# Edits to one core's attention and expert block: router product, denominators, order of pieces

## The chip, the cores and the metric

One core of a Trainium2 chip runs the whole kernel. The metric is the device time of one execution in microseconds (us); lower is better. Work is shared by TensorE (PE; PEld is its weight load), VectorE (DVE), ScalarE (ACT), GpSimd (POOL) and the DMA engines, whose transfers are nearly all issued by SyncE (SP) in the order of its program.

## The reference

```python
def attn(x, wq, wk, wv, wo):        # x: 4 x 1024 x 512, 16 heads of 32
    xq, xk, xv = (x @ w.T for w in (wq, wk, wv))              # split in heads
    scores = einsum('bqhd,bkhd->bhqk', xq, xk)                # not scaled
    probs = softmax(scores, axis=-1)
    return einsum('bhqk,bkhd->bqhd', probs, xv) @ wo.T

def ffn(x, A, B, Wr, br):           # 8 experts of rank 64
    logits = x @ Wr.T + br
    probs = softmax(logits)
    h = einsum('nd,erd->ner', x, A)
    y = einsum('ner,eor->neo', h, B) / 64
    return y[argmax(probs)] * max(probs)                      # the chosen expert alone

x = layernorm(x + attn(x, ...))
x = layernorm(x + ffn(x, ...))
```

## The kernel before

**Slots and halves.** A slot `s` (32 of them: 4 batches of 8 pairs of heads) is one pair of heads of one batch. It is cut into 32 halves (`HALVES`). In each half TensorE writes one 128x512 tile of scores (`score`, L902), ACT takes its exponential into `P` (`exp`, L999), TensorE writes one 128x512 tile for the maxima of the slot after (`max_item`, L892), and DVE reduces that one (L1134). Every second half closes a pair of tiles: POOL adds the new 128x1024 block of `P` to a running sum (`add`, L655 and L658), which is the softmax denominator, and TensorE multiplies the blocks with `V` (`out_block`, L914). In the first eight slots and the last (`tail`), the last two blocks are summed by TensorE and not by POOL.

**Everything else rides along.** The projections, the output product and the experts are pieces which `PLAN` hands to slots and which the loop below it spreads over the halves by `COST`. Such a piece is `qk` (a tile of q or k, L755), `v`, `o` (output product, L799), or, for each tile of 128 tokens, the chain `t1` (transpose, L815), `lg` (router logits, L826), `h` (all experts' first product), `t2` (transpose of what the mask left, L843), `z` (second product). A float32 product is made of three passes over a high and a low part, both rounded: high by high, high by low, low by high (`one_of_three`, 12 matmuls for 512 rows). `lg` does the same with 8 matmuls, as one pass has the high and the low part of the router's weights side by side (16 columns) and the other has the high part alone (8 columns).

**Order.** Each engine's program is written out by loops over the halves, so each engine takes its work strictly in that order. PSUM has two banks `w` for the long pieces and three banks `mx` (`NMX`) that maxima, `den`, `t1`, `t2` and `lg` take in turns: whoever takes a bank first waits until DVE has read what was there three turns earlier. For `t1` and `t2` the high part is copied by ACT (L1032, L1038), and the low part by DVE (`yT_low`, L1161; `hmT_low`, L1166), and this last read frees the bank. In DVE's loop these low parts of the half before stand ahead of the maxima of the current half.

**Denominators.** In half `den_at(s)` of a slot TensorE turns the sum of slot s-1 into denominators (`den`, L866). DVE copies them (L1182), SP spreads them over partitions by four small DMAs (L547), DVE takes the reciprocal (L1193), SP stores it (L552) and loads it back broadcast (L557), and POOL multiplies the attention output by it (`normalise`, L690). The halves of these steps are counted from `den_at`: +1, +7, +8, +9 and +13.

**Split weights and split x.** During batch 0, the high and low parts of `A` and `B` are made by ACT and POOL from a 1 MB load (`load_raw_ab`, L447) and stored as 2 MB (`store_ab`, L451), at halves counted from `SPLIT_AT`. The split parts of x of batches 2 and 3 are stored and loaded again (`again_x`, L439). A `qk` tile goes through the single buffer `split` to DRAM (`store_qk`, L508), and ACT cannot write the next one (`hi_part`, L1008) until that store has landed. At the start of a slot, TensorE's first score waits for the maxima rows (`load_max`, L538).

**The closing part.** After the last slot, `CLOSING` gives the order of the rest of batch 3: the last denominators, eight `o` tiles, and then t1, lg, h, t2, z of eight tiles with seven banks.

## Time and profile before

| | us |
|---|---|
| median of 3 runs | 1566.73 (1564.13 to 1570.22) |
| profiled execution: its own time | 1566.73 |
| its span, first to last instruction | 1564.6 |

| engine | busy us | share of the span |
|---|---|---|
| PE | 1474.6 | 94% |
| PEld | 918.5 | 59% |
| DVE | 982.4 | 63% |
| ACT | 784.0 | 50% |
| POOL | 1153.1 | 74% |

The table is to be read from the engine that has no slack: where an engine is busy for nearly the whole span, any work put on it lengthens the span, and so does any wait of it. Work on the other engines counts only through the waits that it causes. Slots are told apart by time: slot 5 begins near 251 us, slot 9 near 431, slot 16 near 764, and the closing part near 1476.

### The profile page before, as it was taken

Reading aid. Unit: us, or ns where it says so; the run is one execution under the profiler, and the core shown is the slowest. Engines: PE = TensorE matmul, PEld = TensorE weight load, DVE = VectorE, ACT = ScalarE, POOL = GpSimd, SP = SyncE. Lnnn points to the kernel's source line nnn. Section 1 sums busy time; section 2 is a strip of 40 time slices with the busy share of each in tenths; the row PEclk is TensorE's granted clock in tenths of the full one; section 3 lists DMA queues with packets and bytes.
Section 4 is the critical chain, followed back from the end, with each engine's and each line's share of the span. In section 5 each row is a group of like instructions: output and inputs, shape, how many; then the busy total and the mean of one; then the engine's idle time right before and its main releaser. Section 6 shows DMA issues by size and latency. Waiting matters only on the chain.

```text
span 1564.6 us, 21281 instructions
## 1 busy us (share of the span) xinstructions
PE 1474.6 (94%) x7160; PEld 918.5 (59%) x7160; DVE 982.4 (63%) x1850; ACT 784.0 (50%) x1430; POOL 1153.1 (74%) x655
## 2 busy tenths in 40 slices
PE   6999999888999999999999999999999999999997
PEld 5755556555645666666555666666654555665376
DVE  5756766554566667566557667666556667774664
ACT  3455665544545445455445555445544545555332
POOL 0377879766878879777879887878887888898411
PEclk9999999998999999899999999999999999999999
DMA  6455645555154434245533434234534112220001
GB/s 208 111 150 158 206 115 183 149 182 156 39 171 132 134 94 116 79 133 185 168 113 110 142 101 142 63 102 132 188 101 151 42 33 62 54 57 22 21 1 54
DMA packets 81851, 178.34 MB, mean 114 GB/s; under 512 B 19392, under 2 KB 26576, under 8 KB 80080
## 3 DMA queue, kind: packets, MB, share of 16 engines
q1 hardware_dynamic: 80352, 175.40, 37.9%
q8 instruction: 57, 0.93, 0.3%
q0 software_dynamic: 336, 1.07, 0.2%
q10 hardware_dynamic: 1056, 0.52, 0.1%
q14 instruction: 50, 0.41, 0.1%
HBM read 119.30 MB, written 56.88 MB: 113 GB/s over the span
## 4 chain that ended last, share of the span: by engine, by line
PE 75%; DVE 7%; issue 7%; POOL 5%; DMA 3%; ACT 2%; SPq 1%; ACTq 0%; POOLq 0%; DVEq 0%
PE w L755 22%; PE pv L914 14%; PE sc L902 12%; PE mx L892 12%; PE w L799 5%; POOL Psum L658 3%; DVE mxc L1134 3%; PE mx L866 3%; DMA qk_parts<-split 1%; PE mx L755 1%; PE w L807 1%; ACT P L999 1%; DMA den_parts<-spread_s 1%; DVE stats L1223 1%; POOL attT_f L690 1%
## 5 line engine op out<-in xcount | busy, mean ns | idle before, releaser
L1134 DVE TENSOR_REDUCE mxc<-mx 128x1 f32<-128x512 f32 x1024 | 686.6, 687 | 438.2 <-PE mx L892 435.2
L999 ACT ACTIVATE P<-sc 128x512 f32<-128x512 f32 x1024 | 603.2, 598 | 520.5 <-PE sc L902 501.0
L658 POOL TENSOR_TENSOR Psum<-Psum,P 128x1024 f32<-128x1024 f32 x290 | 683.8, 2383 | 40.5 <-ACT P L999 38.5
L902 PE MATMUL sc<-stack 98*128 98x512 f32 x1024 | 466.1, 457 | 19.8 <-ACT P L999 13.0
L892 PE MATMUL mx<-stack 96*128 96x512 f32 x1024 | 411.5, 407 | 15.9 <-DVE turned L1166 7.8
L902 PEld LDWEIGHTS sc<-stack 98*128 98x128 f32 x1024 | 195.3, 191 | 114.6 <-issue 38.9
L914 PE MATMUL pv<-P,V 128*32 128x512 f32 x2048 | 262.5, 632 | 0.0
L892 PEld LDWEIGHTS mx<-stack 96*128 96x128 f32 x1024 | 197.4, 193 | 94.2 <-issue 27.7
L655 POOL TENSOR_TENSOR Psum<-P 128x1024 f32<-128x1024 f32 x50 | 118.9, 2392 | 151.0 <-ACT P L999 112.1
L755 PE MATMUL w<-xT_s,wqk_s 128*128 128x512 f32 x504 | 163.9, 417 | 13.6 <-DVE xT_s L1150 13.6
L914 PEld LDWEIGHTS pv<-P,V 128*32 128x32 f32 x2048 | 59.6, 114 | 140.3 <-issue 114.7
L755 PEld LDWEIGHTS w<-xT_s,wqk_s 128*128 128x128 f32 x504 | 96.2, 196 | 59.3 <-issue 39.1
L658 POOL TENSOR_TENSOR wqk_s_f<-wqk_s_f,P 128x1024 f32<-128x1024 f32 x41 | 97.3, 2396 | 9.8 <-ACT P L999 9.4
L799 PE MATMUL w<-wo_s,attT_f 128*128 128x512 f32 x198 | 102.4, 599 | 0.0
L755 PE MATMUL w<-wb,turned 128*128 128x512 f32 x312 | 99.0, 405 | 2.0 <-issue 1.6
L755 PE MATMUL w<-wide,turned 128*128 128x512 f32 x312 | 100.5, 408 | 0.0
L690 POOL TENSOR_TENSOR attT_f<-pv_s,den_s 64x512 f32<-64x512 f32 x62 | 81.0, 1307 | 24.2 <-issue 11.4
L755 PE MATMUL w<-wide,xT_s 128*128 128x512 f32 x288 | 85.2, 402 | 0.0
L755 PEld LDWEIGHTS w<-wide,turned 128*128 128x128 f32 x312 | 59.1, 193 | 28.4 <-issue 15.8
L755 PEld LDWEIGHTS w<-wb,turned 128*128 128x128 f32 x312 | 57.4, 190 | 30.3 <-issue 17.9
L658 POOL TENSOR_TENSOR wo_s<-wo_s,P 128x1024 f32<-128x1024 f32 x30 | 70.5, 2378 | 2.4 <-ACT P L999 2.2
L667 POOL TENSOR_TENSOR ve<-mv,eps_s 128x2 f32<-128x2 f32 (+1 forms) x33 | 6.5, 197 | 84.5 <-DVE mv L1230 84.4
(172 smaller groups left out, 1276.4 us busy)
## 6 DMA issues: line engine op xcount, KB each, us to landing
stack<-qk_parts SPq DMA_DIRECT2D x186, 256.0 KB, 4.7
qk_parts<-split SPq DMA_DIRECT2D x56, 512.0 KB, 3.4
wqk_s<-wqk_parts SPq DMA_DIRECT2D x40, 512.0 KB, 4.7
den_s<-den_parts SPq DMA_DIRECT2D x124, 64.0 KB, 2.0
xT_s_f<-xT SPq DMA_DIRECT2D x6, 1024.0 KB, 6.8
r_f<-x SPq DMA_DIRECT2D x3, 2048.0 KB, 9.7
wide<-a_parts SPq DMA_DIRECT2D x3, 2048.0 KB, 9.5
out<-r_f SPq DMA_DIRECT2D x12, 512.0 KB, 3.4
```

What stands on the lines that cost most here:

```text
L655: pool.tensor_tensor(sums(s)[:, i, :], P[:, (unit - 2) % NP, :], P[:, unit % NP, :], ALU.add).then_inc(add_done, 1)
L658: pool.tensor_tensor(sums(s)[:, i, :], sums(s)[:, i, :], P[:, unit % NP, :], ALU.add).then_inc(add_done, 1)
L690: pool.tensor_tensor(attT[64 * (p % 2):64 * (p % 2) + 64, p // 2, 512 * c:512 * c + 512], pv_s[64 * c:64 * c + 64, s % 2, :], den_s[64 * c ...
L755: return pe.matmul(bank, weights[i], moving[j], start=(c == 0), stop=(c == PASSES * KT - 1))
L799: done = pe.matmul(bank[:, :], attT[:, kt, 128 * t:128 * t + 128], wo_s[:, kt, :], start=(kt == 0 or only), stop=(kt == KT - 1))
L807: done = pe.matmul(bank[:, :], attT[:, kt, 128 * t:128 * t + 128], wo_s[:, kt, :], start=(kt == 0), stop=(kt == KT - 2))
L866: done = pe.matmul(bank[at:at + HD, :], ones[:, :], block[:, 512 * c:512 * c + 512], start=(n == 0), stop=(n == tail(s)))
L892: pe.matmul(bank[:, :], stack(q, i)[0:3 * HD, 1, 128 * qb:128 * qb + 128], stack(q, i)[0:3 * HD, 0, 512 * c:512 * c + 512], start=True, st ...
L902: pe.matmul(sc[c][:, :], stack(s, i)[0:KS, 0, 128 * kb:128 * kb + 128], stack(s, i)[0:KS, 1, 512 * c:512 * c + 512], start=True, stop=True ...
L914: done = pe.matmul(pv[at:at + HD, :], V[:, kb, HD * head:HD * head + HD], P[:, (UNITS * s + 2 * kb + i) % NP, 512 * c:512 * c + 512], star ...
L999: act.activation(P[:, unit % NP, 512 * c:512 * c + 512], sc[c][:, :], ACT.Exp).then_inc(exp_done, 1)
L1134: dve.tensor_reduce(mxc[:, q % 2, at:at + 1], BANK["max", g][:, :], AX.X, ALU.max).then_inc(mx_done, 1)
```

## The change

It changes the following places, none of which changes what is computed:

- `lg` takes 12 matmuls of 8 columns in place of 8 of 16 and 8 columns in turn; the router's weights lie as two blocks; the logits take one addition on DVE in place of two.
- The low part of the router's weights is made once by DVE, not by POOL.
- In DVE's loop `yT_low` and `hmT_low` come behind the maxima of the half, with the other pieces.
- `den_at` is 3 and not 6 after the slots with a `tail`; the steps after it are at +1, +3, +3, +4 and +8.
- `expert_pieces` places the `qk` tiles of the next batch otherwise between the experts' pieces; 13 and not 14 of them, and 3 and not 2 in the slot that follows.
- In slots 15 and 23 pieces spread over all 32 halves, where they ended at half 27 before; `again_x` comes 4 halves later.
- `B` is split 16 halves earlier, and both split stores come 10 halves earlier after the start of their split.
- `CLOSING` has all `o` tiles ahead of the first `t1`.

```diff
--- before.py
+++ after.py
@@ -75,17 +75,17 @@
         fill = list(fill)
-        some = [(1, 1), (2, 0), (1, 1), (1, 0), (1, 0), (0, 0), (1, 0), (1, 1), (1, 1), (1, 0)] if fill else [(0, 0)] * (KB + 2)
-
-        def take(n, part):
-            return [fill.pop(0) for _ in range(some[n][part])]
+        some = (2, 2, 2, 1, 1, 0, 1, 2, 1, 1) if fill else (0,) * (KB + 2)
+
+        def take(n):
+            return [fill.pop(0) for _ in range(some[n])]
         at = KB * b
-        pieces = take(0, 0) + [("t1", at)] + take(0, 1) + [("lg", at)] + take(1, 0) + [("h", at), ("t1", at + 1)]
+        pieces = [("t1", at)] + take(0) + [("lg", at), ("h", at), ("t1", at + 1)] + take(1)
         for t in range(KB):
             pieces += ([("z", at + t - 1)] if t else []) + [("t2", at + t)]
-            pieces += ([("lg", at + t + 1)] if t + 1 < KB else []) + take(t + 2, 0)
-            pieces += ([("h", at + t + 1)] if t + 1 < KB else []) + take(t + 2, 1) + ([("t1", at + t + 2)] if t + 2 < KB else [])
+            pieces += ([("lg", at + t + 1)] if t + 1 < KB else []) + take(t + 2)
+            pieces += ([("h", at + t + 1)] if t + 1 < KB else []) + ([("t1", at + t + 2)] if t + 2 < KB else [])
         return pieces + fill + [("z", at + KB - 1)]
@@ -118,12 +118,12 @@
             PLAN[at + 1] = outputs[first:6 + first]
-            fill = qks(batch + 1, 0, 14) if not final else []
+            fill = qks(batch + 1, 0, 13) if not final else []
             for n, pieces in enumerate(spread(outputs[6 + first:] + expert_pieces(batch - 1, fill), [1] * 5)):
...
             if not final:
-                TO[at + 7], FROM[at + PAIRS] = 27, 8
-            PLAN[at + 7] = tiles("part", 0, 0, 6) if final else qks(batch + 1, 14, 2) + tiles("v", batch + 1, 0, 4)
+                FROM[at + PAIRS] = 8
+            PLAN[at + 7] = tiles("part", 0, 0, 6) if final else qks(batch + 1, 13, 3) + tiles("v", batch + 1, 0, 4)
@@ -169,10 +169,10 @@
         if batch > 1:
-            AGAIN_X[HALVES * PAIRS * batch - 4] = batch
-
-
-    SPLIT_AT, WR_AT = {"a": HALVES * 4, "b": HALVES * 5 + 24}, HALVES * 2 + 20
+            AGAIN_X[HALVES * PAIRS * batch] = batch
+
+
+    SPLIT_AT, WR_AT = {"a": HALVES * 4, "b": HALVES * 5 + 8}, HALVES * 2 + 20
@@ -206,7 +206,7 @@
-        return 6 if tail(s - 1) else 11 if second(s) != second(s - 1) or s % PAIRS == 2 else 3
+        return 11 if not tail(s - 1) and (second(s) != second(s - 1) or s % PAIRS == 2) else 3
@@ -241,9 +241,8 @@
     FIRST = KB * (B - 1)
-    CLOSING = [("part", KB - 2), ("den", LAST), ("part", KB - 1)] + [("o", FIRST + t) for t in range(5)]
-    CLOSING += [("t1", FIRST), ("o", FIRST + 5), ("lg", FIRST), ("o", FIRST + 6), ("h", FIRST), ("t1", FIRST + 1), ("o", FIRST + 7)]
-    CLOSING += [("lg", FIRST + 1)]
+    CLOSING = [("part", KB - 2), ("den", LAST), ("part", KB - 1)] + [("o", FIRST + t) for t in range(KB)]
+    CLOSING += [("t1", FIRST), ("lg", FIRST), ("h", FIRST), ("t1", FIRST + 1), ("lg", FIRST + 1)]
     for t in range(KB):
...
@@ -402,7 +401,7 @@
         def norm_half(s):
-            return HALVES * (s + 2) + 4 if s and s % PAIRS == 0 else den_half(s) + 13
+            return HALVES * (s + 2) + 4 if s and s % PAIRS == 0 else den_half(s) + 8
@@ -604,7 +603,7 @@
                         load_raw_ab(n)
-                    if half == place + 34:
+                    if half == place + 24:
                         store_ab(n)
@@ -616,7 +615,7 @@
                     load_res(b)
-                for after, job in ((1, spread_den), (8, store_rec), (9, load_rden)):
+                for after, job in ((1, spread_den), (3, store_rec), (4, load_rden)):
                     if s and h == den_at(s) + after:
...
@@ -716,9 +715,6 @@
                     x_low(*X_LOW[half])
-                if half == WR_AT + 1:
-                    pool.wait_ge(wr_hi, 1)
-                    pool.tensor_tensor(wr_s[:, :, 1, :], wr_f[:, :, 1, :], wr_s[:, :, 0, :].bitcast(f32), ALU.subtract).then_inc(wr_lo, 1)
                 for n, place in enumerate(SPLIT_AT.values()):
@@ -816,16 +812,12 @@
             def lg(n, _, bank):
-
                 pe.wait_ge(yT_done, n + 1)
...
                     pe.wait_ge(wr_lo, 1)
-                for kt in range(KT):
-                    for i in range(2):
-                        columns = (2 - i) * E
-                        done = pe.matmul(bank[:, 0:columns], yT[:, i, 128 * kt:128 * kt + 128],
-                                         wr_s[:, kt, :, :].rearrange("p a e -> p (a e)")[:, 0:columns],
-                                         start=(kt == 0 and i == 0), stop=(kt == KT - 1 and i == 1))
+                for c in range(PASSES * KT):
+                    kt, at = c // PASSES, slice(128 * (c // PASSES), 128 * (c // PASSES) + 128)
+                    done = one_of_three(bank[:, 0:E], [yT[:, i, at] for i in range(2)], [wr_s[:, i, kt, :] for i in range(2)], c)
                 done.then_inc(lg_ready, 1)
@@ -1098,7 +1090,7 @@
                     act.wait_ge(tail_loaded, 32)
-                    act.activation(wr_s[:, :, 0, :], wr_f[:, :, 1, :], ACT.Copy).then_inc(wr_hi, 1)
+                    act.activation(wr_s[:, 0, :, :], wr_f[:, 1, :, :], ACT.Copy).then_inc(wr_hi, 1)
                 for n, place in enumerate(SPLIT_AT.values()):
@@ -1258,19 +1250,17 @@
                     dve.wait_ge(tail_loaded, 32)
-                dve.tensor_tensor(lpart[:, :], bank[:, E:2 * E], br_s[:, :], ALU.add).then_inc(bias_done, 1)
-                dve.wait_ge(bias_done, 2 * n + 1)
-                dve.tensor_tensor(bank[:, 2 * E:3 * E], bank[:, 0:E], lpart[:, :], ALU.add).then_inc(bias_done, 1)
-                dve.wait_ge(bias_done, 2 * n + 2)
+                dve.tensor_tensor(bank[:, E:2 * E], bank[:, 0:E], br_s[:, :], ALU.add).then_inc(bias_done, 1)
+                dve.wait_ge(bias_done, n + 1)
                 if n:
                     dve.wait_ge(lexp_done, n)
-                dve.tensor_copy(logits[:, :], bank[:, 2 * E:3 * E])
-                dve.tensor_reduce(nlmax[:, :], bank[:, 2 * E:3 * E], AX.X, ALU.max, negate=True).then_inc(lmax_done, 1)
-                dve.tensor_reduce(lmax[:, :], bank[:, 2 * E:3 * E], AX.X, ALU.max).then_inc(lmax_done, 1)
+                dve.tensor_copy(logits[:, :], bank[:, E:2 * E])
+                dve.tensor_reduce(nlmax[:, :], bank[:, E:2 * E], AX.X, ALU.max, negate=True).then_inc(lmax_done, 1)
+                dve.tensor_reduce(lmax[:, :], bank[:, E:2 * E], AX.X, ALU.max).then_inc(lmax_done, 1)
                 dve.wait_ge(lmax_done, 2 * n + 2)
...
                     dve.wait_ge(hm_done, n)
-                dve.scalar_tensor_tensor(out=eq[:, :], in0=bank[:, 2 * E:3 * E], scalar=lmax[:, :], in1=rank[:, :],
+                dve.scalar_tensor_tensor(out=eq[:, :], in0=bank[:, E:2 * E], scalar=lmax[:, :], in1=rank[:, :],
                                          op0=ALU.is_ge, op1=ALU.mult).then_inc(eq_done, 1)
@@ -1323,17 +1313,15 @@
                 s, h = divmod(half, HALVES)
-                for kind, n in ENDS.get(half - 1, ()):
-                    if kind == "t1":
-                        yT_low(n, BANK[kind, n])
-                    elif kind == "t2":
-                        hmT_low(n, BANK[kind, n])
                 for g in ITEMS[half]:
...
                     x_low_passed(*X_LOW[half])
+                if half == WR_AT + 1:
+                    dve.wait_ge(wr_hi, 1)
+                    dve.tensor_tensor(wr_s[:, 1, :, :], wr_f[:, 1, :, :], wr_s[:, 0, :, :].bitcast(f32), ALU.subtract).then_inc(wr_lo, 1)
                 for kind, n in ENDS.get(half - 1, ()):
@@ -1344,15 +1332,19 @@
                         add_experts(n, bank)
+                    elif kind == "t1":
+                        yT_low(n, bank)
                     elif kind == "lg":
...
                         masked(n, bank)
+                    elif kind == "t2":
+                        hmT_low(n, bank)
                 if s and h == den_at(s):
...
                     inverse_sum(n)
-                if s and h == den_at(s) + 7:
+                if s and h == den_at(s) + 3:
                     reciprocal(s - 1)
```

The order of three places, before and after. Lines after are 8 lower at most places, as the new program is shorter.

SP's queue from the last third of slot 4 to the start of slot 5, before (`qk_parts` is the store of a qk tile, `wqk_s` a weight load, `mrow` the maxima rows for the next slot):

```order
L508 DMA qk_parts<-split 128x2x512 x2
L477 DMA wqk_s<-wqk_parts 128x1024
L538 DMA stack<-mrow 1x8x128 x4
L514 DMA stack<-qk_parts 32x2x1024 x3
L508 DMA qk_parts<-split 128x2x512
L451 DMA a_parts<-r 128x4096
L547 DMA spread_s<-den_s 32x1x16 x4
L508 DMA qk_parts<-split 128x2x512
```

The same stretch after:

```order
L450 DMA a_parts<-r 128x4096
L507 DMA qk_parts<-split 128x2x512
L476 DMA wqk_s<-wqk_parts 128x1024
L537 DMA stack<-mrow 1x8x128 x4
L513 DMA stack<-qk_parts 32x2x1024 x3
L446 DMA r_f<-bT 128x4x512
L507 DMA qk_parts<-split 128x2x512
L546 DMA spread_s<-den_s 32x1x16 x4
```

The 2 MB store `a_parts` stood behind a qk store, early in slot 5; now it stands ahead of one, and ahead of a weight load and the maxima rows of slot 5. The load of `bT` (`r_f<-bT`) has come from later in slot 5 to its start, ahead of the qk store there. `b_parts` moves likewise, from slot 6 ahead of its maxima rows to the start of slot 6 ahead of a qk store.

DVE in slot 12, before, from the end of an expert tile (L1250, L1223) past the low part of `t2` (L1166) to the router logits (`mx0` to `mx2` are the three banks):

```order
L1229 BN_AGGR mv<-stats 128x2
L1230 BN_AGGR mv<-stats 128x2
L1166 SCALAR_TENSOR_TENSOR turned<-mx1,turned 128x512
L1134 TENSOR_REDUCE mxc<-mx2 128x1
L1134 TENSOR_REDUCE mxc<-mx1 128x1
L1261 TENSOR_TENSOR lpart<-mx0,br_s 128x8
L1263 TENSOR_TENSOR mx0<-mx0,lpart 128x8
```

A like place after:

```order
L1221 BN_AGGR mv<-stats 128x2
L1222 BN_AGGR mv<-stats 128x2
L1126 TENSOR_REDUCE mxc<-mx2 128x1
L1158 SCALAR_TENSOR_TENSOR turned<-mx1,turned 128x512
L1126 TENSOR_REDUCE mxc<-mx1 128x1
L1253 TENSOR_TENSOR mx0<-mx0,br_s 128x8
L1257 COPY logits<-mx0 128x8
```

The low part was ahead of the first of the two maxima and is now between them, and one addition is gone behind it. (The places of other tiles differ in which piece stands before; a low part follows the maxima of its half everywhere.)

TensorE in the closing part, before, from the first `o` tiles (L799) to the router product of the first tile (L826):

```order
L799 MATMUL sc<-wo_s,attT_f 128x512 x2
L799 MATMUL w<-wo_s,attT_f 128x512 x2
L815 MATMUL mx<-ident,xT_s_f 128x128 x4
L799 MATMUL mx<-wo_s,attT_f 128x512
L826 MATMUL mx<-wr_s,turned 128x16
L826 MATMUL mx<-wr_s,turned 128x8
L826 MATMUL mx<-wr_s,turned 128x16
```

And after, to the router product of the second tile:

```order
L795 MATMUL mx<-wo_s,attT_f 128x512
L795 MATMUL sc<-wo_s,attT_f 128x512 x2
L795 MATMUL w<-wo_s,attT_f 128x512 x2
L795 MATMUL mx<-wo_s,attT_f 128x512 x3
L811 MATMUL sc<-ident,xT_s_f 128x128 x4
L751 MATMUL sc<-wr_s,turned 128x8 x12
L751 MATMUL w<-wide,turned 128x512 x12
L811 MATMUL w<-ident,xT_s_f 128x128 x4
L751 MATMUL mx<-wr_s,turned 128x8 x12
```

Before, the first transpose (L815) and the first router product were between `o` tiles; after, eight `o` tiles come first. A router product is now 12 matmuls of 8 columns.

## Rows read from the trace of the kernel before

**Rows 1.** Page, part 1: each engine's busy time, share of the span, instructions
```profile
PE 1474.6 (94%) x7160; PEld 918.5 (59%) x7160; DVE 982.4 (63%) x1850; ACT 784.0 (50%) x1430; POOL 1153.1 (74%) x655
```

**Rows 2.** Waits of TensorE: who waited for whom, us in total, times, longest
```profile
PE sc L902 <- ACT P L999: 13.0, 6, 6.8
PE mx L866 <- POOL Psum L658: 10.9, 6, 2.8
PE mx L892 <- DVE turned L1166: 7.8, 11, 0.9
PE sc L902 <- DMA stack<-mrow: 5.9, 2, 5.4
PE mx L826 <- DVE turned L1166: 4.3, 4, 1.6
PE mx L826 <- DVE turned L1161: 3.4, 3, 1.7
```

**Rows 3.** Groups by line and form: busy us, mean ns, idle before
```profile
L1134 DVE TENSOR_REDUCE mxc<-mx 128x1 f32<-128x512 f32 x1024 | 686.6, 687 | 438.2 <-PE mx L892 435.2
L1263 DVE TENSOR_TENSOR mx<-mx,lpart 128x8 f32<-128x8 f32 x28 | 4.9, 174 | 1.0
```

**Rows 4.** Timeline, slot 12: start, us, engine, line, tiles, [idle before <-releaser]
```profile
583.63 0.97 PEld L826 LDWEIGHTS mx<-wr_s,turned 128*128 128x128 f32 x8 [0.31 <-DVE mxc L1134]
585.17 0.66 DVE L1166 SCALAR_TENSOR_TENSOR turned<-mx,turned 128x512 fp32r<-128x512 f32 x1
585.88 0.50 PE L892 MATMUL mx<-stack 96*128 96x512 f32 x1 [0.86 <-DVE turned L1166]
```

**Rows 5.** Timeline, slots 4 and 5: qk stores, ACT's use of split
```profile
242.99 0.38 SPq L508 DMA_DIRECT2D qk_parts<-split  x1
249.95 0.60 ACT L1008 ACTIVATE split<-w 128x512 fp32r<-128x512 f32 x1
```

**Rows 6.** Timeline, slots 5 and 7: loads, then stalls of ACT and TensorE
```profile
274.89 0.40 SPq L447 DMA_DIRECT2D r_f<-bT  x1
282.70 0.60 ACT L1008 ACTIVATE split<-w 128x512 fp32r<-128x512 f32 x1 [4.94 <-DMA qk_parts<-split]
283.83 0.59 PE L902 MATMUL sc<-stack 98*128 98x512 f32 x1 [4.39 <-ACT P L999]
...
361.28 0.40 SPq L462 DMA_DIRECT2D r_f<-x  x1
373.13 0.79 PE L902 MATMUL sc<-stack 98*128 98x512 f32 x1 [6.83 <-ACT P L999]
```

**Rows 7.** Landing of the store issued at 361.7: count, KB, us to landing
```profile
qk_parts<-split SPq DMA_DIRECT2D x1, 512.0 KB, 10.2
```

**Rows 8.** Timeline, slot 9: from the denominator's copy to its reciprocal
```profile
435.65 0.69 DVE L1182 COPY den_s<-mx 128x512 f32<-128x512 f32 x1 [2.88 <-PE mx L866]
447.81 0.25 DVE L1193 RECIPROCAL spread_s<-spread_s 128x16 f32<-128x16 f32 x1 [0.75 <-DMA spread_s<-den_s]
```

**Rows 9.** Timeline, closing part: first gates and adds, one later projection
```profile
1490.70 0.68 DVE L1241 TENSOR_TENSOR xT_s_f<-mx,xT_s_f 128x512 f32<-128x512 f32 x1
1490.94 1.03 PE L826 MATMUL mx<-wr_s,turned 128*128 128x16 f32 x8 [1.06 <-DVE turned L1161]
1491.42 0.69 DVE L1223 BATCH_NORM_STATS2 stats<-xT_s_f 128x6 f32<-128x512 f32 x1
1492.36 4.95 PE L755 MATMUL sc<-wide,turned 128*128 128x512 f32 x12
1499.25 1.02 PE L826 MATMUL mx<-wr_s,turned 128*128 128x16 f32 x8 [0.65 <-DVE turned L1161]
1507.91 3.04 PE L755 MATMUL mx<-wide,turned 128*128 128x512 f32 x12
```

**Rows 10.** Windows of the closing part: third figure from the end is TensorE's granted clock
```profile
1492.00:1497.00 5.00, 5.00 (x14) 3.44 (x14) 2.68 (x14) 1.81 (x4) 1.23 (x4) 0.66 0.00 0
1504.00:1524.00 20.00, 20.00 (x111) 16.89 (x110) 12.56 (x39) 4.85 (x11) 1.23 (x4) 1.00 0.00 1
```

6 lines of the change are left out of this document (3 added, 3 removed).

## The prediction, made before the changed kernel ran

> **What bounds the kernel now.** I read the page's busy times first. TensorE is busy for 94% of the span, and no other engine comes near [rows 1]. The reader is to see that 1564.6 us of span leave about 90 us in which TensorE stands still, so work that is put on it must lengthen the run unless it falls into one of these gaps. Next I read the list of TensorE's waits, to see which gaps there are and who closes them [rows 2]. Apart from the start, they are: ACT's exponentials, 13.0 us in 6 waits; POOL's sums ahead of the denominators, 10.9 us in 6; DVE's low part of `t2`, 7.8 us ahead of maxima and 4.3 us ahead of `lg`; the maxima rows, one wait of 5.4 us; DVE's low part of `t1` ahead of `lg`, 3.4 us. Then the timeline around the longest of each kind, to see what was late behind the engine that is named [rows 4 to 9]. Durations come from one profiled execution of 1566.73 us, which is also the median of the three runs, so the sum is made against 1566.7.
>
> **The router product.** 32 tiles take 12 matmuls in place of 8. Eight of them with their weight loads took 0.97 us of PEld [rows 4], or 0.121 us each, and each has a load of 128 columns, whether it then moves 8 or 16. Four more are 0.485 us: 8 tiles in the closing part give 3.9 us, where TensorE runs without a gap once it is going, and 24 in the slots give 11.6 us. In 11 places, though, a maximum right behind `lg` waits for DVE to free the bank of `t2` [rows 2, 4], and there the longer `lg` only eats the wait: 11 x 0.485 = 5.3 us come off, 6.3 us stay. Bounds: 0 (all 24 in gaps) and 11.6. DVE's dropped addition was 174 ns (28 of the 32 are in that row) [rows 3]; DVE is idle at some other time of the half, and I take 0 for it (bounds -5.6 and 0).
>
> The Trainium skill has it otherwise: "TensorE: Matmul & The Clock Gate", section Back-to-back issue gap, states about 60 cycles for a matmul of 1 to 64 columns. At the full clock that is an estimate of 25 ns, and 128 more would be 3.2 us in all in place of 15.5. The trace's 121 ns with a weight load between speaks against it here.
>
> **Low parts behind the maxima.** A low part on DVE lasts 0.66 us and a maximum 0.69 [rows 3, 4]. In the place shown, DVE begins the low part at 585.17 without a gap ahead of it, so DVE and not ACT is last; TensorE gets the bank at 585.88 after a wait of 0.86 (same rows). Put behind one maximum, whose tile TensorE wrote before `lg`, the low part ends 0.69 us later, and so does the wait. That goes for the 11 + 4 waits on `t2` and one of the waits on `t1` that lies in the slots [rows 2]: 16 x 0.69 = 11.0 us. Of the 48 low parts in the slots, 32 cause no wait now. Where their slack is under 0.69 they will; most have ten halves of other work behind them and I take 1 us for all (bounds 0 and 22). Bounds of the whole edit: 0, if the maximum fills time in which DVE waits for ACT, and 33.
>
> **The closing part.** TensorE could start the first `lg` at 1490.94 because DVE did the low part of tile 0 ahead of the adding of tiles 5 to 7. Each such adding with its statistics takes 0.68 + 0.69 = 1.4 us [rows 9], and every second one 0.3 more. After the change all three come first: the first `lg` starts some 4.7 us later, near 1495.7. `h` behind it takes 3.0 us at the granted clock of 1.00 (2.4 GHz) or 4.95 us as now, where it ran at a mean of 0.66 after a stretch with gaps [rows 9, 10]. Then come `t1` (0.6), ACT's copy and DVE's low part with nothing left to do beside them (1.5 us), and the second `lg` starts between 1502.3 and 1504.3, where it started at 1499.25. Without the 0.485 us already counted that is 2.6 to 4.5 us; I take 3.6. From there on the order is the old one.
>
> **Batch 0: the big transfers.** `hi_part` on ACT needs the qk store before it to have landed. In a quiet stretch there are 7.0 us between them (242.99 to 249.95) [rows 5]. With 2 MB issued just ahead the store needed 10.2 us [rows 7]. Four places change:
> - `a_parts` now stands ahead of the store in the last quarter of slot 4, and of slot 5's maxima rows. ACT waits 10.2 - 7.0 = 3.2 us; the rows, with a weight load ahead of them too, land some 4.5 us late. The two overlap: +4.5.
> - The load of `bT` caused the wait of 4.39 us at 283.8 [rows 6]. At the start of slot 5 it has a stack load of 0.75 MB ahead and again a qk store behind; I take 1 us there: -3.4.
> - `b_parts` leaves the place where it delayed the maxima rows of slot 7 by 5.4 us [rows 2], and comes ahead of a qk store and behind a stack load: some 12 to 14 us to landing against 7 to 8 in hand: +5.0 - 5.4.
> - `load_res` at 361.28 and then 6.83 us of wait [rows 6]. SP was late there, since it sat in `load_rden` behind a stack load. With the denominator's steps eight halves earlier it isn't, and the same transfers begin 3.7 us sooner: -3.7.
>
> Together -3.0. Bounds: -16.6 (every stall gone) and +10 (all of them stay, and two are added).
>
> **Denominators.** The reciprocal now stands 3 halves behind the copy, 4.2 us at 1.4 us a half (slots 9 and 16 begin near 431 and 764, which gives 1.4 to 1.5), and DVE waits there for the small spreading DMAs. In most slots these have landed by then. In slot 9 they come behind 4 MB: copy at 435.65, landed at 447.8 [rows 8]. DVE would come at about 440.5 and stand for 7.3 us. Behind it are queued the maxima of the next halves; TensorE has three banks and can go on for about 4.1 us, so it waits 3.2. Slots 6, 15, 17 and 23 have 2 MB ahead of the spread; I take 0.8 us for all four. +4.0, bounds 0 and 20.
>
> The multiplication on POOL comes 5 halves (8 in the early slots) earlier, so that POOL has more adds left in which to catch up before the next `den`. The six waits for it are 10.9 us [rows 2]; I take 6 back (bounds 0 and all 10.9), since in slots 15 and 23 POOL will itself wait for the reciprocals. `again_x` 4 halves later leaves 8 halves, 11.3 us, for 2 MB and a stack load, 9 to 13 us: +1.5 for two (0 to 8). The other places of `qk` tiles and the low part of the router's weights move work of the same length: 0.
>
> **Sum:** 6.3 + 3.9 + 11.0 + 1.0 + 3.6 - 3.0 + 4.0 - 6.0 + 1.5 = 22.3 us, so 1566.7 + 22.3 = 1589.0 us.
>
> **The rivals.**
> - *The gaps swallow it.* If a maximum on DVE fits into waits for ACT and `lg` into TensorE's gaps, the low parts cost 3 us, `lg` 3.9 + 3, the closing order 2.6, and batch 0 and POOL's waits give 3 + 6 back, with 2 us for the denominators: +5.5, 1572. For it: DVE is busy for 63% only. Against it: in the place shown DVE has no gap.
> - *The repeated weights are free.* Two of the three passes have the same high part as weights. If the second does not load it, 4 of the 12 loads go and `lg` is as long as before: -10.2 and 1579. Against it: PEld has as many entries as PE [rows 1], though here neighbouring matmuls never share weights.
> - *Faster.* One mechanism: earlier reciprocals free SP and POOL, so that the 16.6 us of the three stalls in batch 0 and POOL's 10.9 us vanish. It decides if the two split stores no longer meet a qk store or maxima rows; then 6.3 + 3.9 + 11.0 + 3.6 - 16.6 - 10.9 = -2.7, and with low parts at 3 us -10.7: 1556. Against it: both stores now stand right ahead of a qk store.
> - *DVE stands behind the DMA queue.* The reciprocal waits in full in slots 6, 9, 15, 16, 17, 23 and 24, with 2 to 4 MB ahead of the spread, and TensorE loses 2 to 4 us in each: +14, 1603. For it: slot 9 [rows 8]. Against it: three banks cover 4 us. The Trainium skill, "DMA: Bandwidth & Descriptors", section Queues, rings and completion order, says that each DMA engine takes descriptors in ring order, by which a small transfer does wait behind a big one of the same issuer.
>
> **How the numbers follow.** The forecast has 0.60, the gaps that swallow it 0.13, the free weights 0.05, the faster case 0.05, DVE behind the queue 0.17. The forecast's own range is 1578 to 1600; with the case above it, and most of that below, the range is 1571 to 1606. A measurement here can tell 0.5% (7.8 us) from no change: faster is the faster case, 0.05; same is the swallowing case with a little of the forecast's lower tail, 0.14; slower is the rest, 0.81.
>
> **What would show it.** Router product: 12 weight loads near 1.45 us. Low parts: waits of maxima and `lg` for L1158 near 20 us in all, 1.5 us each. Closing part: first `lg` 4 to 5 us later against the first `o`. Batch 0: a stall at the start of slot 5 and one in slot 6, none at the start of slot 7, a shorter one in slot 7. Denominators: DVE waits for `spread_s`, longest in slot 9. POOL: fewer waits of `den`. The prediction is wrong if TensorE's waits in the slots don't grow, or if the reciprocal's waits reach TensorE in more than two slots.

## The result and the profile after

The changed kernel took 1629.95 us (median of 4 runs, 1628.31 to 1633.37) against 1567.17 before: a ratio of 1.0404, 95% interval 1.0377 to 1.0430. Slower was right; 63 us is nearly three times the 22.3 of my sum, and outside my range. The profiled execution, from which the rows below come, took 1632.1 us. The page, part 1, of the changed kernel, beside [rows 1]:

```profile
PE 1509.3 (93%) x7288; PEld 948.9 (58%) x7288; DVE 989.0 (61%) x1819; ACT 785.8 (48%) x1430; POOL 1153.1 (71%) x654
```

TensorE has 128 more matmuls, as it should, and is busy for 34.7 us more, where 128 at 0.121 us are 15.5. It also stands still for 31 us more (121.0 against 90.0). The list of TensorE's waits in the changed kernel (who waited for whom; us in total, times, longest):

```profile
PE mx L884 <- DVE mxc L1126: 16.7, 5, 9.4
...
PE mx L884 <- DVE turned L1158: 13.1, 14, 1.5
PE mx L751 <- DVE turned L1158: 12.9, 6, 3.0
PE sc L894 <- ACT P L991: 7.0, 6, 3.2
PE mx L858 <- POOL wo_s L657: 6.1, 1, 6.1
...
PE sc L894 <- DMA stack<-mrow: 5.4, 2, 4.8
...
PE mx L858 <- POOL Psum L657: 0.9, 3, 0.5
```

The low parts (L1158) are up from 7.8 and 4.3 [rows 2] to 13.1 and 12.9, ACT is down from 13.0 to 7.0, POOL's 10.9 is down to 0.9 with one new wait of 6.1. And at the top stands a wait that I had not foreseen at all: 9.4 us for a maximum.

To see where the rest went, cut both runs into four stretches at the copies of `pv`: slots 0 to 8, 9 and 10, 11 to 31, closing part. In windows, the columns are start:end, length, busy us (instructions) of PE, PEld, DVE, ACT, POOL, then the granted clock of TensorE (1.00 is 2.4 GHz, 0.50 is 1.2), DMA share, GB/s. The kernel before:

```profile
0.00:438.49 438.49, 399.39 (x1943) 248.40 (x1944) 268.83 (x440) 221.29 (x397) 292.54 (x147) 0.97 0.52 155
438.49:533.51 95.02, 92.55 (x424) 53.25 (x425) 62.23 (x123) 50.06 (x89) 80.42 (x52) 1.00 0.44 135
533.51:1471.71 938.20, 903.24 (x4432) 559.30 (x4433) 596.53 (x1134) 488.82 (x896) 769.42 (x420) 0.97 0.35 102
1471.71:1564.60 92.89, 79.41 (x364) 57.53 (x364) 54.85 (x153) 23.78 (x49) 10.75 (x36) 0.92 0.06 23
```

The changed kernel:

```profile
0.00:444.31 444.31, 399.29 (x1943) 250.36 (x1944) 278.67 (x441) 221.16 (x396) 292.05 (x146) 0.97 0.49 149
444.31:549.12 104.81, 94.90 (x411) 52.41 (x412) 59.97 (x113) 48.93 (x88) 80.42 (x52) 0.93 0.39 127
549.12:1529.63 980.51, 932.08 (x4541) 583.84 (x4542) 596.40 (x1120) 491.62 (x898) 769.91 (x420) 0.95 0.34 99
1529.63:1630.30 100.67, 83.01 (x396) 62.31 (x396) 54.00 (x145) 24.11 (x49) 10.75 (x36) 0.92 0.06 22
```

So +5.8, +9.8, +42.3 and +7.8 us. In the third stretch TensorE stands still for 13.5 more and is busy for 28.8 more, with 109 more matmuls and the clock at 0.95 in place of 0.97.

### The profile page after: what moved, and what is told of

Its sections match the earlier page's. It is cut to its first block, busy times and chain, and to the rows that moved or that the text cites. A ratio compares the mean times of both kernels' runs of the same rounds, so it can differ in the third digit from the quotient of the medians.

```text
span 1630.3 us, 21504 instructions
## 1 busy us (share of the span) xinstructions
PE 1509.3 (93%) x7288; PEld 948.9 (58%) x7288; DVE 989.0 (61%) x1819; ACT 785.8 (48%) x1430; POOL 1153.1 (71%) x654
## 4 chain that ended last, share of the span: by engine, by line
PE 77%; DVE 9%; issue 6%; DMA 4%; POOL 2%; ACT 1%; SPq 1%; ACTq 0%; POOLq 0%; DVEq 0%
PE w L751 23%; PE pv L906 14%; PE mx L884 13%; PE sc L894 12%; PE w L795 5%; DVE mxc L1126 3%; PE mx L751 3%; PE mx L858 3%; DMA spread_s<-den_s 2%; POOL Psum L657 1%; PE w L803 1%; PE sc L751 1%; DVE stats L1215 1%; DVE r_f L1242 1%; DVE turned L1158 1%
## 5 line engine op out<-in xcount | busy, mean ns | idle before, releaser
L894 PE MATMUL sc<-stack 98*128 98x512 f32 x1024 | 470.1, 461 | 12.9 <-ACT P L991 7.0
L884 PE MATMUL mx<-stack 96*128 96x512 f32 x1024 | 417.3, 412 | 37.5 <-DVE mxc L1126 16.7
L751 PE MATMUL w<-xT_s,wqk_s 128*128 128x512 f32 x504 | 168.1, 424 | 17.6 <-DVE xT_s L1142 13.4
L751 PE MATMUL w<-wide,turned 128*128 128x512 f32 x324 | 106.0, 416 | 0.0
L751 PEld LDWEIGHTS w<-wide,turned 128*128 128x128 f32 x324 | 62.7, 198 | 30.4 <-issue 16.7
## 6 DMA issues: line engine op xcount, KB each, us to landing
r_f<-x SPq DMA_DIRECT2D x3, 2048.0 KB, 11.1
```

The lines of the kernel that those rows point to most:

```text
L751: return pe.matmul(bank, weights[i], moving[j], start=(c == 0), stop=(c == PASSES * KT - 1))
L884: pe.matmul(bank[:, :], stack(q, i)[0:3 * HD, 1, 128 * qb:128 * qb + 128], stack(q, i)[0:3 * HD, 0, 512 * c:512 * c + 512], start=True, st ...
L894: pe.matmul(sc[c][:, :], stack(s, i)[0:KS, 0, 128 * kb:128 * kb + 128], stack(s, i)[0:KS, 1, 512 * c:512 * c + 512], start=True, stop=True ...
```

## The experiments

The kernel before ran beside every group of runs, at medians of 1564.7 to 1568.0. "Undone" means: the changed kernel without that part. Costs are differences between medians. From the single times I estimate their 95% interval at 4 to 9 us to each side where a kernel ran four or five times, and at 4 where both ran nine or ten times. Rows show one execution each, and that need not be the median one.

**Single parts undone.** Low parts first again (the loop with `yT_low` and `hmT_low` ahead of the maxima is back):

```diff
                 for kind, n in ENDS.get(half - 1, ()):
+                    if kind == "t1":
+                        yT_low(n, BANK[kind, n])
+                    elif kind == "t2":
+                        hmT_low(n, BANK[kind, n])
                 for g in ITEMS[half]:
```

> The changed kernel with one part undone: the low parts of yT and hmT are again made ahead of the maxima and of all other pieces of the half. My sum had 12 for that part (16 times 0.69, and 1.0). In the trace of the changed kernel TensorE's waits for these low parts (line 1158) are 26 us against 12 before, 14 more. Theory A (the waits and nothing else): 1616 to 1618. Rival B (each wait is followed by short matmuls at a low clock, so that it costs about half again): 1608 to 1613. Rival C (the waits move to the maxima, which now come later): 1624 to 1630.

Measured: 1596.9, ratio 1.0181 (1.0141 to 1.0220). All theories were too small: this part alone is 33 of the 63 us. Its third stretch:

```profile
551.25:1491.56 940.31, 908.06 (x4541) 572.92 (x4542) 594.08 (x1120) 491.57 (x898) 769.96 (x420) 0.98 0.35 103
```

Against the changed kernel: 40.2 us shorter, of which 16.2 are TensorE's standing still and 24.0 its busy time, with the same 4541 matmuls. The granted clock is 0.98 in place of 0.95. Over the whole span the profile gives mean clocks of 0.968 of 1590.0 us and 0.953 of 1630.3, so 51 and 77 us of full clock are lost: 26 more, beside 24.6 us more of busy time. These 40 us are more than the 33 between the medians, as the profiled execution here was the fastest of its four (1591.8), with the highest clock of them (0.962 to 0.968; 0.951 to 0.955 in the changed kernel).

The router's low weights on POOL again:

```diff
-                    dve.tensor_tensor(wr_s[:, 1, :, :], wr_f[:, 1, :, :], wr_s[:, 0, :, :].bitcast(f32), ALU.subtract).then_inc(wr_lo, 1)
+                    pool.tensor_tensor(wr_s[:, 1, :, :], wr_f[:, 1, :, :], wr_s[:, 0, :, :].bitcast(f32), ALU.subtract).then_inc(wr_lo, 1)
```

> The changed kernel with one part undone: the low part of the router's weights is made on POOL again, behind its adds, instead of on DVE. In the trace of the changed kernel that 128x32 subtraction held DVE for 11.19 us (163.49 to 174.68) and TensorE then waited 9.44 us for the maximum behind it, where before POOL did it in 249 ns. Theory A (it costs its stall and the low clock behind it): 1618, that is 9.4 for the wait and 2 to 3 for the clock, 12 below the changed kernel. Rival B (the slots behind it were held by something else and take the time back): 1628 to 1630, within 2 of the changed kernel. Slot 2 is shorter by about 12 in A, in B slots 3 to 5 are longer by what slot 2 gains.

Measured: 1622.8, ratio 1.0354 (1.0314 to 1.0394), 7 below the changed kernel (2 to 12), so A in kind, smaller in size.

The logits in 8 matmuls again:

```diff
-                for c in range(PASSES * KT):
+                for kt in range(KT):
+                    for i in range(2):
+                        columns = (2 - i) * E
+                        done = pe.matmul(bank[:, 0:columns], yT[:, i, 128 * kt:128 * kt + 128],
```

> The changed kernel with one part undone: the router's logits are again 8 matmuls of up to 64 columns, high and low part of the weights side by side, and two additions on DVE, in place of 12 matmuls of 32 columns and one addition. My sum had +10.2 for that part in and behind the slots. Theory A (the work, 32 times 0.31 to 0.36 us, less what DVE saves): 1619 to 1621. Theory B (as in A, and the 12 small matmuls keep the granted clock low for what follows): 1610 to 1616. Rival C (TensorE is waited for by nobody there): 1627 or more.

(The matmuls have 8 columns, and 8 and 16 in the old form; the 32 and 64 in that text are wrong.) Measured: 1623.4, ratio 1.0356 (1.0317 to 1.0395): 6.5 less, against my 10.2. It lies between A and C, and with some 7 us to each side it decides neither; it speaks against B.

**What the low part waits for.** The low parts behind the maxima, but ahead of the other pieces of the half:

```diff
                 for g in ITEMS[half]:
                     max_item(g)
+                for kind, n in ENDS.get(half - 1, ()):
+                    if kind == "t1":
+                        yT_low(n, BANK[kind, n])
+                    elif kind == "t2":
+                        hmT_low(n, BANK[kind, n])
```

> The changed kernel with the low parts of yT and hmT behind the maxima of the half, but ahead of the half's other pieces (the sum with attention, the experts' sum and its statistics, the score, the mask). With them ahead of everything the changed kernel took 1596.9, with them behind everything 1630. My sum charged one maximum of 0.69 for each of 16 places, 11 in all, and 1.0 for the rest. Theory A (the maxima cost what I charged, the other pieces the rest of the 33): 1608, that is 1597 plus 11. Theory B (each wait drags a stretch of half clock behind it, so the maxima alone cost about twice what they take): 1615 to 1620. Theory C (the maxima cost little, since the matmuls queued ahead cover 0.69; the other pieces carry it): 1597 to 1602.

Measured: 1621.4, ratio 1.0361 (1.0329 to 1.0392), 1.4 above B's range and far from A and C. Its third stretch:

```profile
551.26:1518.36 967.10, 924.90 (x4541) 579.94 (x4542) 595.97 (x1120) 491.67 (x898) 769.40 (x420) 0.96 0.34 100
```

Against the run with the low parts first, TensorE stands still for 10.0 us more (42.2 against 32.2) and is busy for 16.8 more. The 10.0 is my step (16 times 0.69 was 11.0). The 16.8 is the clock, which I had at nothing (0.96 against 0.98). By the medians the whole is 24.5 and not 29, which leaves some 14 for the clock; over four executions it was 0.952 to 0.956 here and 0.962 to 0.968 there.

**Delay or order?** Same kernel as with the low parts first, plus one idle maximum on DVE:

```diff
                     elif kind == "t2":
+                        dve.tensor_reduce(one[:, :], still[:, :].to_broadcast([128, 512]), AX.X, ALU.max)
                         hmT_low(n, BANK[kind, n])
```

> The changed kernel with the low parts ahead of everything (1596.9), and ahead of each of its 32 low parts of hmT one extra maximum on DVE over 256 columns of a constant, whose result nobody reads; it should last some 0.35 to 0.4. Nothing is reordered: the low part only comes later by that. Theory A (a later low part costs what it is late, where TensorE waits for it, and nothing else): 15 or 16 places by 0.35 is 5 to 6, 1602 to 1603. Theory B (each longer wait also brings a stretch at half clock, as the slots 11 to 31 showed: 10.0 more of waiting and 16.8 more of busy TensorE): 2 to 3 times as much, 1607 to 1614. Rival C (the order on DVE, not the delay, cost the time): 1597 to 1599.

> As the run before, with an extra maximum over 512 columns, as long as one of the maxima (0.69). Theory A (the wait alone): 11 more than 1596.9, 1608. Theory B (the wait and half clock behind it): 1617 to 1624, as where the low parts stood behind the real maxima (1621.4). Rival C (the order, not the delay): 1597 to 1601. If B holds, the busy time of TensorE in slots 11 to 31 is 10 to 17 above the 908.1 of the run without extra work, though its instructions are the same.

Measured: 1610.3, ratio 1.0265 (1.0204 to 1.0325), and 1616.2, ratio 1.0316 (1.0264 to 1.0369). The extra instruction took 402 and 669 ns, 24 times (only the 24 tiles in the slots have it, not 32). So 13 and 19 us more than 1596.9: B for the first and 1 us short of it for the second. The second (19.3, some 7 to each side) excludes C, and A narrowly; the first (13.4, some 8 to each side) excludes C alone. The third stretch of the run with 512 columns:

```profile
551.80:1520.86 969.06, 927.27 (x4541) 580.74 (x4542) 607.49 (x1144) 491.92 (x899) 769.86 (x420) 0.96 0.34 100
```

Against the low parts first TensorE stands still for 9.5 more and is busy for 19.2 more, with nothing reordered and no instruction added on it. (This profiled execution was the slowest of its four, 1621.05; by the medians 19.3 in all leave some 10 for the clock.) So a delay alone brings the low clock, summed over the slots: the mean granted clock is 0.955 to 0.958 in its four executions, against 0.962 to 0.968 in the four with the low parts first. At a single place the length of the wait doesn't settle it. Take the `lg` at slot 27, half 2. It waits 1.38 us where the low part comes first, and 1.99 in the changed kernel. The six us before it stand at 1.00 in both runs. Windows of twice four us from its start, with the low parts first:

```profile
1299.20:1303.20 4.00, 4.00 (x31) 2.21 (x32) 2.61 (x9) 0.61 (x2) 3.17 (x2) 1.00 0.14 30
1303.20:1307.20 4.00, 4.00 (x18) 3.23 (x19) 2.77 (x4) 3.14 (x8) 2.01 (x1) 1.00 0.00 0
```

The changed kernel, from the start of the same `lg`:

```profile
1324.10:1328.10 4.00, 4.00 (x18) 3.23 (x22) 0.75 (x2) 0.60 (x1) 0.00 (x0) 0.51 0.01 2
1328.10:1332.10 4.00, 4.00 (x20) 1.18 (x13) 1.26 (x7) 0.66 (x2) 0.00 (x0) 0.64 0.00 0
```

The clock is 0.51 and 0.64 in place of 1.00 and 1.00: (0.49 + 0.36) x 4 = 3.4 us. But in the kernel before the same `lg` also waits 1.38 us, also after six us at 1.00, and the clock falls:

```profile
1273.64 1.60 PE L826 MATMUL mx<-wr_s,turned 128*128 128x16 f32 x8 [1.38 <-DVE turned L1166]
```

```profile
1273.64:1277.64 4.00, 4.00 (x18) 2.34 (x22) 2.37 (x8) 0.60 (x1) 2.21 (x1) 0.54 0.11 24
1277.64:1281.64 4.00, 4.00 (x18) 1.72 (x11) 0.79 (x4) 1.14 (x2) 0.00 (x0) 0.61 0.00 0
```

In the five runs in which the wait here is 1.97 to 1.99 us the clock of the next four is 0.50 to 0.60. On the other hand 1.65 us at slot 30, half 25 keeps 1.00 in both runs, and so does 2.24 us there in the run with 512 columns. What else decides it stays open, so the sum over the slots has to be measured. The Trainium skill, "TensorE: Matmul & The Clock Gate", section HAM oscillation, tells of kernels in which TensorE's waits between bursts of matmuls let the clock fall again and again; these rows agree that it falls behind waits (0.51 behind 1.99 us), though here not behind each.

**The 11 us subtraction.** In the changed kernel the subtraction of 128x32 for the router's low weights is on DVE. Timeline (start, us, engine, line, tiles), changed kernel:

```profile
155.97 18.65 POOL L657 TENSOR_TENSOR Psum<-Psum,P 128x1024 f32<-128x1024 f32 x8
163.49 11.19 DVE L1324 TENSOR_TENSOR wr_s<-wr_s_f,wr_s 128x32 fp32r<-128x32 f32 x1
175.33 0.79 PE L884 MATMUL mx<-stack 96*128 96x512 f32 x1 [9.44 <-DVE mxc L1126]
```

POOL did it in 249 ns. On DVE it ends at 174.68, when POOL's eight adds end (174.62). I moved it alone, in the kernel before, and repeated it at two places into a buffer that nobody reads:

```diff
-                    pool.tensor_tensor(wr_s[:, :, 1, :], wr_f[:, :, 1, :], wr_s[:, :, 0, :].bitcast(f32), ALU.subtract).then_inc(wr_lo, 1)
+                    dve.tensor_tensor(wr_s[:, :, 1, :], wr_f[:, :, 1, :], wr_s[:, :, 0, :].bitcast(f32), ALU.subtract).then_inc(wr_lo, 1)
+                if half in (HALVES * 4 + 26, HALVES * 5 + 3):
+                    dve.tensor_tensor(probe[:, :, :], wr_s[:, :, 1, :].bitcast(f32), wr_s[:, :, 0, :].bitcast(f32), ALU.subtract)
```

> The kernel before with only the move of that subtraction to DVE, and with two extra copies of the same instruction on DVE, which write to a buffer that nobody reads: the second at slot 4, half 26, where POOL adds P without a pause, the third at slot 5, half 3, where POOL is mostly idle and a 2 MB store runs. Theory A (DVE, with both inputs in SBUF, stands while POOL adds without a pause): the first takes about 11 us again, the second several us, the third about 0.2; time 1578 plus the length of the second. Rival B (the first use of a form of instruction costs a load of code): first 11, second and third 0.2; time 1578. Rival C (the 2 MB transfer that runs at the same moment): first 11, second 0.2, third several us.

Measured: 1565.0, ratio 0.9995 (0.9970 to 1.0021): nothing. No theory had the durations. Timeline:

```profile
164.07 2.65 POOL L691 TENSOR_TENSOR attT_f<-pv_s,den_s 64x512 f32<-64x512 f32 x2 [1.46 <-issue]
164.28 1.12 DVE L1337 TENSOR_TENSOR wr_s<-wr_s_f,wr_s 128x32 fp32r<-128x32 f32 x1
```

The first took 1.12 us and ended at 165.40, with the first of POOL's two multiplications; the second took 0.27, the third 2.97. B has fallen (the third is long), C was not excluded. So 32 probes in the kernel before, in four slots:

```diff
+                if half in PROBE:
+                    if half % 2:
+                        dve.tensor_tensor(probe[:, :, :], wr_s[:, :, 1, :].bitcast(f32), wr_s[:, :, 0, :].bitcast(f32), ALU.subtract)
+                    else:
+                        dve.tensor_reduce(one[:, :], wr_s[:, :, 0, :].bitcast(f32), AX.XY, ALU.max)
```

> The kernel before with 32 small extra instructions on DVE, at halves 7, 8, 13, 14, 19, 20, 29 and 30 of slots 4, 5, 9 and 12, which write to buffers that nobody reads: at odd halves the subtraction of 128x32 with both inputs in SBUF, at even halves a maximum over 128x32 with one input in SBUF. Theory A (with both inputs in SBUF DVE stands until POOL's unbroken string of adds ends; with one input it doesn't): at odd halves 0.25 where POOL is idle, and where a string of adds runs the time to the end of that string, up to 10; at even halves 0.2 throughout. Theory B (any read of SBUF by DVE stands behind POOL): the even ones are long too. Theory C (a 2 MB transfer does it): long ones only in slots 4 and 5, near 244 to 290, and none in slots 9 and 12.

Measured: 1578.3, a single run. The groups (count, then ns: min/median/max), kernel with the probes:

```profile
L1342 DVE TENSOR_TENSOR probe<-wr_s x16: 183/2044/7469, 227.8 to 628.3; 128x32 fp32r<-128x32 f32 x16
...
L1344 DVE TENSOR_REDUCE one<-wr_s x16: 164/171/180, 230.6 to 636.3; 128x1 f32<-128x32 f32 x16
```

And its timeline at two of them:

```profile
248.28 11.77 POOL L660 TENSOR_TENSOR Psum<-Psum,P 128x1024 f32<-128x1024 f32 x5
254.93 0.46 DVE L1342 TENSOR_TENSOR probe<-wr_s 128x32 fp32r<-128x32 f32 x1
...
628.35 7.47 DVE L1342 TENSOR_TENSOR probe<-wr_s 128x32 fp32r<-128x32 f32 x1
628.77 6.99 POOL L660 TENSOR_TENSOR Psum<-Psum,P 128x1024 f32<-128x1024 f32 x3
```

With one input in SBUF the probe never waits. With two it ends when an instruction of POOL ends: at 255.39, where the third of five adds ends (248.28 + 3 x 2.354 = 255.34), but also at 635.82, where three adds that came after it have all ended (635.76). B and C have fallen (the longest is in slot 12). The Trainium skill, "SBUF — State Buffer", section SBUF: two separate sides, has a DVE instruction with two SBUF inputs contend with a GpSimd instruction that reads SBUF, the first to start holding the shared ports for the whole instruction. The trace agrees on who contends; in how long, the measurement decides: 7.47 and 11.19 us span three and four of POOL's adds of 2.33, all begun while DVE stood. When POOL lets DVE in at the end of one instruction and when only at the end of a string stays open.

Why 1.12 us in one kernel and 11.19 in the other? The run with the denominators of batch 0 taken early (below), with and without the move (the same two lines as above, without the probes):

> The kernel with the denominators of batch 0 taken early (1557.1), and the low part of the router's weights made on DVE. The same move alone in the kernel before cost nothing (1565.0 against 1565.6; the subtraction took 1.12 us, beside POOL's two normalising instructions), in the changed kernel 11.19 us, where the normalising came 10 us earlier and DVE met an unbroken string of POOL's adds. Theory A (it costs when, and because, the earlier normalising puts it beside that string): the subtraction takes 8 to 12 us and ends within 0.1 of the end of POOL's string, TensorE waits 6 to 10 for the maxima, time 1565 to 1568. Rival B (something else in the changed kernel stretched it): about 1 us, 1557.

Measured: 1572.2, ratio 1.0042 (1.0019 to 1.0065), 15 above the same kernel without the move (some 4 to each side); TensorE waits 9.43. (Undoing the move in the changed kernel gave 7, 2 to 12, for a wait of 9.44; what makes it dearer here, if anything does, isn't shown.) Timeline:

```profile
155.64 18.65 POOL L658 TENSOR_TENSOR Psum<-Psum,P 128x1024 f32<-128x1024 f32 x8
...
163.15 11.19 DVE L1336 TENSOR_TENSOR wr_s<-wr_s_f,wr_s 128x32 fp32r<-128x32 f32 x1
```

A holds, and costs more than I said. The move was free in the old order of POOL; the change to the denominators put eight adds where the multiplications had been.

**Denominators.** First batch 0 alone:

```diff
-        return 6 if tail(s - 1) else 11 if second(s) != second(s - 1) or s % PAIRS == 2 else 3
+        return 3 if tail(s - 1) else 11 if second(s) != second(s - 1) or s % PAIRS == 2 else 3
-            return HALVES * (s + 2) + 4 if s and s % PAIRS == 0 else den_half(s) + 13
+            return HALVES * (s + 2) + 4 if s and s % PAIRS == 0 else den_half(s) + (8 if tail(s) else 13)
-                if s and h == den_at(s) + 7:
+                if s and h == den_at(s) + (3 if tail(s - 1) else 7):
```

(and `store_rec`, `load_rden` at 3 and 4 halves there).

> The kernel before with the change to the denominators in batch 0 alone: taken at half 3 for slots 1 to 8, with the jobs 1, 3 and 4 halves later, the reciprocal 3 and the normalising 8 halves later; all other slots as before. In the comparison of the two traces slots 6 to 8 were 18.6 shorter and slots 4, 5 and 9 were 18.5 longer. Theory A (the gain in slots 6 to 8 comes with the denominators, the loss in slots 4 and 5 with the earlier stores of the aT and bT parts, that in slot 9 with the reciprocal there): 1550 to 1556. Rival B (the gain comes with the stores): 1562 to 1570. Rival C (gain and loss are one thing, POOL's adds at other times): 1560 to 1566, and slots 4 and 5 are longer here too.

Measured: 1557.1, ratio 0.9958 (0.9931 to 0.9984), between A and C. From copy to copy of `pv`, stretches 7 and 8 are 12.2 shorter and stretch 4 is 6.9 longer. Timeline:

```profile
272.68 0.42 SPq L508 DMA_DIRECT2D qk_parts<-split  x1
...
277.04 0.40 SPq L447 DMA_DIRECT2D r_f<-bT  x1
...
286.58 0.60 ACT L1008 ACTIVATE split<-w 128x512 fp32r<-128x512 f32 x1 [0.33 <-DMA qk_parts<-split]
...
371.89 0.50 PE L902 MATMUL sc<-stack 98*128 98x512 f32 x1 [2.15 <-ACT P L999]
```

The stall of 4.39 that I had given to the place of `bT`'s load [rows 6] is gone with that load where it was: SP had stood in the denominator's steps, so that the qk store came behind the load. The 6.83 in slot 7 is 2.15, as I had it. Then all slots:

(as in the changed kernel)

> The kernel before with the whole change to the denominators (all slots), and nothing else. Against the run with batch 0 alone (1557.1) it adds the later slots: the jobs at 1, 3 and 4 halves, the reciprocal 3 halves and the normalising 8 halves behind the denominators. In the changed kernel the copy-outs of slots 9 and 10 were 10 further apart in all than before, my sum had 4.0 for it, and 6.0 of gain from POOL. Theory A (the reciprocal that waits 7.4 in slot 9 makes TensorE wait 6 and then run 5 us at half clock): 1566 to 1570. Rival B (my sum): 1551 to 1556. Rival C (the stretch in slot 9 is made by other parts of the change): 1557.

Measured: 1570.8, ratio 1.0036 (1.0013 to 1.0060): the gain is spent, 0.8 above A's range and far from B and C. Its second stretch, and the row in its list of waits in slot 9:

```profile
434.25:539.53 105.28, 96.71 (x424) 54.28 (x425) 62.17 (x123) 49.99 (x89) 80.47 (x52) 0.95 0.42 135
```

```profile
PE mx L892 <- DVE mxc L1134: 6.4, 2, 6.0
```

Slots 9 and 10 take 10.3 more than before: 6.1 of standing still, 4.2 of busy time at the lower clock. In the changed kernel the same place reads:

```profile
457.14 0.25 DVE L1185 RECIPROCAL spread_s<-spread_s 128x16 f32<-128x16 f32 x1 [7.39 <-DMA spread_s<-den_s]
...
458.00 0.80 PE L884 MATMUL mx<-stack 96*128 96x512 f32 x1 [6.20 <-DVE mxc L1126]
```

**What is left.** Three parts undone at once:

> The changed kernel with three parts undone at once: the low parts ahead of all pieces, the router's low weights on POOL, the logits in 8 matmuls. Each undone alone gave 33, 7 and 6.5. Theory A (they add up): 1583. Rival B (the waits for the low parts are what made the longer logits cost time, so the two overlap): 1586 to 1590. Rival C (without the waits the logits' whole work shows, so it gains more): 1575 to 1580.

Measured: 1587.3, ratio 1.0145 (1.0117 to 1.0173): 42.6 less, not 46.7. That is in B's range, but the 4 us to A lie within the noise, so it doesn't decide between them. That left 16.5 above the denominators alone. Each remaining part, added to them. First the places of the `qk` tiles, with 13 and 3 tiles for 14 and 2, and slots 15 and 23 spread over all halves (the other lines of the plan, as in the changed kernel):

```diff
-        some = [(1, 1), (2, 0), (1, 1), (1, 0), (1, 0), (0, 0), (1, 0), (1, 1), (1, 1), (1, 0)] if fill else [(0, 0)] * (KB + 2)
+        some = (2, 2, 2, 1, 1, 0, 1, 2, 1, 1) if fill else (0,) * (KB + 2)
```

> The kernel before with the change to the denominators in all slots (1570.8), and with the places of the qk tiles between the experts' pieces as in the changed kernel. My sum had 0 for the places. The run with low parts, logits and the low weights undone (1587.3) is 16.5 above the denominators alone; what is left in it is these places, the later load of x again, the split's transfers and the closing order. Theory A (the places cost most of it, since work of the same length leaves other gaps): 1577 to 1582. Rival B (my sum): 1569 to 1573. Rival C (they give something back): under 1567.

Measured: 1585.4, ratio 1.0128 (1.0097 to 1.0158): 14.6 for places that I had at 0, more than any theory. Waits of TensorE in it:

```profile
PE mx L892 <- DMA stack<-qk_parts: 7.6, 2, 3.9
...
PE w L755 <- DMA wqk_s<-wqk_parts: 4.0, 2, 2.0
```

The `stack` waits (3.7 and 3.9, half 8 of slots 16 and 24) and those for `wqk_parts` (slots 15 and 23) are new: tiles that come at other halves meet other transfers. The sum of standing still in slots 11 to 31 is 7.5 above the denominators alone, that of busy time 11.1, of which a part is 17 matmuls that slots 9 and 10 had before. The denominators' profiled execution was also the fastest of its ten, so these two sums come out too large beside the 14.6.

```diff
-            AGAIN_X[HALVES * PAIRS * batch - 4] = batch
+            AGAIN_X[HALVES * PAIRS * batch] = batch
```

> As the run before, and x loaded again 4 halves later in batches 2 and 3, which my sum had at 1.5 for two places (bounds 0 and 8); in the changed kernel TensorE waits 2.7 and 1.2 at half 8 of slots 16 and 24. Theory A (the waits themselves, and the slots' clock stays up): 2 to 4 above the run without it. Theory B (with half clock behind them): 5 to 8. Rival C (the load lands in time and something else waits there): within 1.

Measured: 1580.0, ratio 1.0091 (1.0056 to 1.0126): 5.5 less, where every theory had more or nothing. With some 7 us to each side its sign isn't certain; the `stack` waits of 3.7 and 3.9 have gone, and waits of 1.5 and 1.9 stand ahead of the first matmuls on x (`w<-wide,xT_s`).

```diff
-    CLOSING += [("t1", FIRST), ("o", FIRST + 5), ("lg", FIRST), ("o", FIRST + 6), ("h", FIRST), ("t1", FIRST + 1), ("o", FIRST + 7)]
+    CLOSING += [("t1", FIRST), ("lg", FIRST), ("h", FIRST), ("t1", FIRST + 1), ("lg", FIRST + 1)]
```

> The kernel before with the denominators' change in all slots (1570.8) and the closing order of the changed kernel: all eight output projections ahead of the first experts' tile. My sum had 3.6 (2.6 to 4.5). Theory A (the wait of 5 for the first low part, less what the experts' tiles no longer wait in between): 1574 to 1576. Theory B (and half clock behind it): 1577 to 1580; with logits and low parts as before, the closing part was 99.8 in the run with three parts undone, against 92.9 before and 90.8 with the denominators alone.

Measured: 1578.0, ratio 1.0080 (1.0060 to 1.0100): 7.2 (some 4 to each side), so B. Timeline of it, and then of the changed kernel:

```profile
1495.64 1.84 PE L825 MATMUL sc<-wr_s,turned 128*128 128x16 f32 x8 [4.85 <-DVE turned L1160]
```

```profile
1554.08 2.69 PE L751 MATMUL sc<-wr_s,turned 128*128 128x8 f32 x12 [5.67 <-DVE turned L1153]
...
1563.00 1.47 PE L751 MATMUL mx<-wr_s,turned 128*128 128x8 f32 x12 [1.50 <-DVE turned L1153]
```

**A faster kernel.** The denominators of batch 0 early, and the parts' stores moved:

```diff
-    SPLIT_AT, WR_AT = {"a": HALVES * 4, "b": HALVES * 5 + 24}, HALVES * 2 + 20
+    SPLIT_AT, WR_AT = {"a": HALVES * 4, "b": HALVES * 5 + 6}, HALVES * 2 + 20
-                    if half == place + 34:
+                    if half == place + 28:
```

> As the run with the denominators of batch 0 alone, and the transfers of the parts of aT and bT moved: the store of aT's parts from slot 5, half 2 to slot 4, half 28 (just behind the load of the maxima's row, which the changed kernel's store at half 24 delayed by 4.8), bT's raw load to slot 4, half 30, and the store of its parts from slot 6, half 26 to slot 6, half 2. Theory A (the stall at the start of slot 7 in the kernel before, 5.4 for the maxima's row, and the one on the residual's load come from the late store, and go): 6 to 9 below the run without the move, 1543 to 1550. Rival B (the same stores delay another load): within 3 of it. Rival C (POOL and ScalarE do the splitting amid the work of slot 5 and hold TensorE): 3 to 6 above it.

Measured: 1560.2, ratio 0.9966 (0.9942 to 0.9990): 3 above the run without the move (some 4 to each side), so A has fallen, and nothing is gained. The stall for the maxima rows (5.0) went, and one of 5.7 for POOL's sums at slot 6, half 3 came: the splitting on POOL now lay ahead of them. Then the denominators later where POOL is late:

```diff
+        late = {3: 5, 5: 7, 6: 8, 11: 6, 16: 6, 24: 6}
+        return late[s] if s in late else 3 if tail(s - 1) else 11 if second(s) != second(s - 1) or s % PAIRS == 2 else 3
```

> The kernel with the denominators of batch 0 early and the stores of aT's and bT's parts moved (1560.2), and with the denominators a few halves later in six slots in which TensorE waited for POOL's sums: slot 3 at half 5, 5 at 7, 6 at 8, 11, 16 and 24 at 6. Those waits are 1.4, 4.8, 5.7, 1.4, 2.7 and 2.8. Theory A (the waits go and nothing takes their place): 10 to 17 below, 1543 to 1550. Rival B (the later normalising holds POOL's adds and so ScalarE's buffers, as in the kernel before): 1556 to 1564. Rival C (in slots 11, 16 and 24 the gain of each is a wait in the next slot): 1549 to 1555.

Measured: 1548.2, ratio 0.9888 (0.9864 to 0.9912), 1.1% faster than the kernel before and inside A. Its first two stretches:

```profile
0.00:423.04 423.04, 395.25 (x1943) 248.64 (x1944) 268.29 (x440) 221.17 (x397) 292.64 (x147) 0.98 0.52 157
423.04:516.41 93.37, 91.87 (x416) 52.85 (x417) 61.22 (x122) 49.91 (x89) 80.41 (x52) 1.00 0.49 153
```

15.5 and 1.7 us shorter than before; slots 11, 16 and 24 gave nothing (the third stretch is 937.1, against 938.2 before and 932.5 in the run without the later places), which is C's part.

## Why the prediction was right and wrong, step by step

Told by differences of medians, which stand on 4 to 23 runs each, with the intervals given above.

- *Low parts behind the maxima*: 12.0 predicted, 33 measured, the largest miss. The failed step is "16 x 0.69 = 11.0": it priced a wait by its own length. The standing still was 10.0, as worked out, and the lower clock behind it added 16.8 in the profiled executions, some 14 by the medians. The delays put in on DVE show the same without any change of order. A second term was missing too. I put the low part behind one maximum, but it is behind every piece of the half, which is 6.2 more of standing still and 7.2 of busy time in the rows (8.5 in all by the medians). Changed kernel:

```profile
580.82 0.73 DVE L1242 SCALAR_TENSOR_TENSOR r_f<-w,lrec,r_f 128x512 f32<-128x512 f32 x1
581.58 0.69 DVE L1215 BATCH_NORM_STATS2 stats<-r_f 128x6 f32<-128x512 f32 x1
582.19 0.67 DVE L1158 SCALAR_TENSOR_TENSOR turned<-mx,turned 128x512 fp32r<-128x512 f32 x1
...
582.92 2.25 PE L751 MATMUL mx<-wr_s,turned 128*128 128x8 f32 x12 [3.02 <-DVE turned L1158]
```

  The experts' sum and its statistics, 1.4 us, are ahead of the low part; TensorE waits 3.02, and its 12 matmuls then take 2.25 in place of 1.47.
- *The router product*: 10.2 predicted, 6.5 measured, some 7 to each side, so the term is neither confirmed nor refuted. The 12 matmuls take 1.47 us at the full clock (predicted 1.45).
- *Places of the qk tiles, and the router's low weights: 0*: 14.6 (some 5 to each side) and 7 measured. "Work of the same length" is no reason for 0. The tiles meet other transfers; the subtraction has the same length only where POOL isn't adding, and the cover that hid it (POOL's multiplications) was moved by another part of the same change.
- *Denominators*: 4.0 - 6.0 predicted, +4.0 measured (2 to 9 by the interval of the ratio). DVE waits 7.39 for the spread in slot 9, as predicted (7.3). TensorE waits 6.2, not 3.2, so the cover of 4.1 us by three banks was about 1.2, and 4.2 of busy time come on top. That is the rival in which DVE stands behind the DMA queue, but in one slot, not seven. A gain came in batch 0 (7.6 for the whole change there), though not in the waits for POOL to which I gave it: ACT's waits fell from 13.0 to 4.1 in the run with batch 0 alone, POOL's rose from 10.9 to 14.3.
- *Batch 0's transfers*: -3.0 predicted. The stall at the start of slot 5 came (4.8 against 4.5), the 5.4 at slot 7 went, the 6.83 fell to 2.53. The credit for `bT` was right in sum and wrong in cause; the wait of 6.1 at slot 6, half 3 wasn't foreseen. These moves were run only together with others; the three-part run (1587.3), less the separately measured places, x and closing order, leaves about 0 for them, some 7 to each side. Its slots 0 to 8, in which they lie, take 434.4 us, and those of the run with the denominators alone 434.3.
- *x again*: +1.5 predicted, -5.5 measured with the new places, some 7 to each side; alone it wasn't run.
- *Closing order*: 3.6 predicted, 7.2 measured. The first `lg` came 5.2 us later (24.45 us from the last copy of `pv` in place of 19.23; 4.7 predicted); the other 2 us are within the noise, and the granted clock in that stretch was 0.88 in the run with this order and the denominators, against 0.92 in the kernel before:

```profile
1472.01:1571.80 99.79, 82.59 (x364) 60.69 (x364) 55.09 (x153) 23.75 (x49) 10.74 (x36) 0.88 0.06 22
```

The parts make 4.0 + 14.6 - 5.5 + 7.2 + 0 + 42.6 = 62.9, of 62.8. That is no check: the 0 is what was left over, and the 42.6 holds the low parts, the low weights and the router product together.

## What to carry to other kernels

Price a new wait of a nearly saturated TensorE by what it costs with the clock behind it: here the delays of 0.4 and 0.67 us at 24 places cost 13 and 19 us, where TensorE stood still for 5.2 and 9.5 more. Take it over many waits: a single one may cost several us or nothing. Keep what releases TensorE at the front of its engine's queue. Moving work between engines at equal length is only free in the order in which it was looked at: check what the other parts of the change put beside it, on DVE and POOL above all.

## What the hardware showed that I had not expected

- A DVE instruction with both inputs in SBUF, 0.18 us by itself, stood for up to 11.19 us beside POOL's adds, through the starts of four of them; with one input it stayed at 0.16 to 0.18 in 16 of 16.
- At one place, 1.99 us of waiting brought a granted clock of 0.51 and 0.64 over the next eight us. At the same place 1.38 us left it at 1.00 in one run and brought 0.54 and 0.61 in another, each time after six us at 1.00.
